# A token tower on one core: GpSimd's head transfers behind block 1's transposes, ScalarE's copies of blocks 1 and 5 and the scale of the recurrent weights in other places

## The chip, the cores and the metric

The kernel runs on one core of one Trainium2 chip. The metric is the device time of one launch in microseconds (us). The engines are called PE (TensorE), ACT (ScalarE), DVE (VectorE), POOL (GpSimd) and SP (SyncE, which here only issues DMA transfers).

## What is computed

32 sequences of 256 token ids pick rows of 512 values from a table of 32000. An attention-like layer and a ternary feed-forward layer are each added to them.

```python
h = table[x]                                   # rows 31996.. come from the extra table
n = layernorm(h)
ct = concat([shift_by_one(n), n], -1)
z = sigmoid(relu(ct @ W_act.T))                # pairs (re, im)
mag = sqrt(re*re + im*im); m = cummax(mag, time)
kv = running_complex_product((re / m, im / m), time)
r = sigmoid(relu(ct @ W_rec.T))
h = h + (kv @ W_val.T) * r ** 4
x_q = ternary(layernorm(h)); w = ternary(weight) + rram_variation
h = h + x_q @ w.T
```

## The kernel before

The 8192 tokens are worked in 16 blocks of 512 (two sequences each). Even and odd positions of a sequence are kept apart: the product with W_act for both is built of a shared even part E and two differences, D3 for the odd and D1 for the even rows. Every operand is split into two float16 halves, hi and lo, and each product is three products of halves.

For a block, in order of the work:
- POOL gathers four tiles of 128 rows into one of five slots of `h` (`gather`), by DMAs whose descriptors it writes itself; DVE takes their statistics (`norm_stats`), POOL the inverse deviation (`inverse_std`), DVE the bias (`norm_bias`).
- ACT writes the normed odd and even rows (`norm_odd`, `norm_even`) and the hi halves (`x_hi`), DVE the lo halves (`x_lo`) and the differences; SP moves odd rows on by a row (`shift`) and issues six DMA transposes in the order E hi, E lo, D3 hi, D3 lo, D1 hi, D1 lo (`x_transposes`, L206).
- PE makes the act product (L344): first E for both halves of the channels (`act_shared`), then D3 and D1 (`act_rest`). Between them ACT copies E's bank to the odd rows' bank (`act_copy`, L536); D3 of a half waits for its copy. `act_shared` also waits for the gate sigmoids of the block before.
- ACT and DVE turn z into kv: sigmoids, squares, logarithms, four groups of scans on DVE (L838), exponential (`modulus_exp`), arctangent, reduction of the angle (L965 to L971), sines, the parts (L978), the hi half `kv_hi` on ACT and the lo half `kv_lo` on DVE (L985, L993).
- PE multiplies kv with the value weights (`val_product`, L432), makes the recurrent product (L405, with a copy of its own, L541, and the gate sigmoids L646), and the feed-forward product of the block two before (L446).

Blocks overlap: while PE is in block i, ACT and DVE prepare block i + 1 and finish block i - 1. The order on each engine is written out by hand: blocks 0 to 3 line by line, the rest in a loop from 4 to 15. Every engine works through its own list in order, and a wait holds all that stands behind it. Semaphores tie the lists together.

The head also prepares four weights. Each gets a scale from its largest absolute value: DVE reduces it, a small PE matmul against ones spreads it (`bound`, L380), DVE makes a power of two of it (`weight_scale`, four small operations at L851 to L858), ACT writes the hi half (`weight_hi`, L499) and DVE the lo half, the remainder (`weight_lo`, L864). POOL adds the two taps of the recurrent weights (L305). The load of w_ffn goes to slot 4 of `h`, that of w_var to the buffer of the value weights, both issued by POOL; each may start only when the lo half of what lay there is done (`s_wlo`). Slots 2 to 4 of `h` hold the recurrent weights at first, so the gathers of blocks 2 and 3 wait for them too.

POOL's main loop before the change runs over the blocks: at i = 0 the load of w_ffn, `gather(2)`, `inverse_std(2)`; at i = 1 the load of w_var, `gather(3)`, `plain_std(0)`, `inverse_std(3)`; at i = 2 `gather(4)`, and so on.

Of the kernel before, what the change touches and what calls it, by code (L numbers as in the profile page):

```python
# [60 lines left out]
def tower_kernel(nc, ids, table, w_act, w_val, w_rec, w_ffn, w_var, steps, out):  # L61
    with ExitStack() as ctx:
# [56 lines left out]
        def by_k(flat):  # L119

            return flat.rearrange("p (k c) -> p k c", k=KT)
# [58 lines left out]
        def has(j):  # L180

            return 0 <= j < NBLK
# [83 lines left out]
        @block.gpsimd  # L266
        def _(pool):
            def gather(j):

                for t in (0, 2, 1, 3) if j == 0 else range(TT):  # L270
                    pool.indirect_dma_start(  # L271
                        h[:, j % SLOTS, t, :], None, table,
                        bass.IndirectOffsetOnAxis(ap=rows[:, TT * j + t:TT * j + t + 1], axis=0),
                    ).then_inc(s_first[t] if j == 0 else s_gath[j % SLOTS], 16)

            def inverse_std(j):
                pool.wait_ge(s_ve[0], j + 1)
                pool.wait_ge(s_xo, 2 * j)
                pool.wait_ge(s_xe, 2 * j)
                pool.tensor_tensor(rstd[:, :], ve[0][:, :], half[:, 0, :], ALU.pow).then_inc(s_rstd, 1)  # L280

            def plain_std(j):
                pool.wait_ge(s_ve[1], j + 1)
                pool.tensor_tensor(std[:, :], ve[1][:, :], half[:, 1, :], ALU.pow).then_inc(s_std, 1)  # L284

            pool.memset(xs[:, :, :], 0.0).then_inc(s_zero, 1)
            pool.memset(half[:, 0, :], -0.5).then_inc(s_const, 1)
            pool.memset(half[:, 1, :], 0.5).then_inc(s_const, 1)
            pool.wait_ge(s_const, 2)
            pool.tensor_tensor(std[:, :], half[:, 1, :], half[:, 1, :], ALU.pow).then_inc(s_woken, 1)  # L290
            pool.wait_ge(s_ids, 16)
            gather(0)
            for k in range(KT - 1):
                pool.wait_ge(s_wact[k], 16)
                pool.tensor_tensor(by_k(act_sum)[:, k, :], two_tap(act_nat)[:, k, 0, :], two_tap(act_nat)[:, k, 1, :],
                                   ALU.add).then_inc(s_tap, 1)
            pool.wait_ge(s_ve_even, 1)
            pool.tensor_tensor(rstd[:, 0:TT:2], ve[0][:, 0:TT:2], half[:, 0, 0:TT:2], ALU.pow).then_inc(s_rstd_even, 1)
            pool.wait_ge(s_ve[0], 1)
            pool.tensor_tensor(rstd[:, 1:TT:2], ve[0][:, 1:TT:2], half[:, 0, 1:TT:2], ALU.pow).then_inc(s_rstd, 1)  # L300
            gather(1)
            for k in range(KT):
                pool.wait_ge(s_wrec[k], 16)
            pool.wait_ge(s_lo[D1], 1)
            pool.tensor_tensor(by_k(rec_sum), two_tap(rec_nat)[:, :, 0, :], two_tap(rec_nat)[:, :, 1, :],  # L305
                               ALU.add).then_inc(s_wsum[1], 1)
            inverse_std(1)

            for i in range(NBLK):
                if i == 0:  # L310
                    pool.wait_ge(s_wlo[REC_W], 3)
                    pool.dma_start(by_k(ffn_nat), w_ffn.rearrange("(k p) c -> p k c", p=P)).then_inc(s_wffn, 16)
                if i == 1:
                    pool.wait_ge(s_wlo[VAL_W], 1)
                    pool.dma_start(by_k(var_nat), w_var.rearrange("(k p) c -> p k c", p=P)).then_inc(s_wvar, 16)
                if i == 2:
                    pool.wait_ge(s_sign, 2)
                if has(i + 2):
                    if has(i - 3):
                        pool.wait_ge(s_out, 16 * (i - 2))  # L320
                    gather(i + 2)
                if has(i - 1):
                    plain_std(i - 1)
                if has(i + 2):
                    inverse_std(i + 2)
            for t in range(TT):
                pool.wait_ge(s_ve[1], LAST + t + 1)
                pool.tensor_tensor(std[:, t:t + 1], ve[1][:, t:t + 1], half[:, 1, t:t + 1], ALU.pow)\
                    .then_inc(s_std, 1)
# [162 lines left out]
        def _(act):  # L492
# [38 lines left out]
            def act_copy(i, p):  # L531

                act.wait_ge(s_ashare, 2 * i + p + 1)
                if i == 0:
                    act.wait_ge(s_marked, p + 1)
                act.activation(bank[5 + 2 * p][:, :], bank[4 + 2 * p][:, :], ACT.Copy).then_inc(s_acopy, 1)  # L536
# [162 lines left out]
            tangent(0)  # L699
            arctangent(0)  # L700
            act_copy(1, 0)
            act.wait_ge(s_sc[VAL_W], 4)
            weight_hi(VAL_W, wval[0][:, :, :], by_k(val_nat))
            act_copy(1, 1)
            act.preload_act_table_set("natural_log_exp_and_others")
            modulus_exp(0)
            pair_sines(0)

            for r in range(PAIRS):
# [71 lines left out]
            kv_hi(3)  # L781

            for i in range(4, NBLK):
                if has(i + 1):
                    norm_odd(i + 1)
                if i > 4:
                    act_copy(i, 0)
                if has(i + 1):
                    norm_even(i + 1)
                if i > 4:  # L790
                    act_copy(i, 1)
                    kv_hi(i - 1)
                if has(i + 1):
                    x_hi(i + 1, E)
                squares(i - 1)
                z_sigmoid(i, 0)
                z_sigmoid(i, 1)
                if has(i + 1):
                    x_hi(i + 1, D3)
                z_sigmoid(i, 2)  # L800
                if has(i + 1):
                    x_hi(i + 1, D1)
                z_sigmoid(i, 3)
                z_square(i)
                if i == 4:
                    rec_copy(i, 0)
                logarithms(i)
                if 4 < i < LAST:
                    rec_copy(i, 0)
                if i < LAST:  # L810
                    rec_copy(i, 1)
                modulus_exp(i)
                act.preload_act_table_set("sigmoid_and_others")
                if i == LAST:
                    rec_copy(i, 0)
                tangent(i)
                if i == LAST:
                    rec_copy(i, 1)
                arctangent(i)
                if i < LAST:  # L820
                    for n in range(TT):
                        rec_sigmoid(i, n)
                sines(i)
# [8 lines left out]
        def _(dve):  # L832
# [292 lines left out]
            rec_chunk(3)  # L1125
            dve.wait_ge(s_chunk[1], KT)
            largest(amax[:, REC_W:REC_W + 1], chunk_max[:, 1, :], s_amax[REC_W])
            weight_lo(ACT_W, 4, wact[1][:, D1, :, :], two_tap(act_nat)[:, :, 0, :], wact[0][:, D1, :, :])
            weight_scale(REC_W)

            two_tap_lo(REC_W, 0, wrec, rec_nat, rec_sum)
            norm_stats(1)
# [214 lines left out]
```

## Time and profile before

| | us |
|---|---|
| median of 3 runs | 835.78 |
| lowest, highest run | 831.68, 840.86 |
| the profiled execution | 834.48 |
| its span, first to last instruction | 832.6 |
| PE busy | 789.0 |
| DVE busy | 722.6 |
| ACT busy | 575.6 |
| POOL busy | 146.9 |

Line numbers of the form L344 are lines of the kernel before. Rows of a timeline give the start and the length in us, then engine, line, operation, what is written from what, shape and count; the bracket at the end is the idle time of that engine ahead of the row and what ended it. Matmul ends are modelled, so a row of several matmuls ends a little after the next one starts. PEclk is the clock that TensorE was granted, as a share of its upper level of 2.4 GHz; half is the lower level of 1.2 GHz.

### The profile page before, as it was taken

How to read it: one execution, taken by the hardware profiler on the slowest of the kernel's cores; microseconds unless marked ns; L12 is line 12 of the kernel's file. 1: busy time of each engine (PE TensorE's matmuls, PEld its weight loads, DVE VectorE, ACT ScalarE, POOL GpSimd, SP SyncE). 2: the span in 40 equal slices, each digit the busy share in tenths (PEclk: the TensorE clock that was granted, in tenths of full speed). 3: DMA queues.
4: the chain of work that ended last, by engine and by line, in shares of the span. 5: the costliest groups of instructions: out<-in, count | busy, mean ns of one | idle time of the engine just before them, and what ended most of it. 6: DMA issues, size and time to landing. Idle time of an engine off the chain costs nothing.

```text
span 832.6 us, 12339 instructions
## 1 busy us (share of the span) xinstructions
PE 789.0 (95%) x4746; PEld 467.2 (56%) x4746; DVE 722.6 (87%) x1161; ACT 575.6 (69%) x580; POOL 146.9 (18%) x114
## 2 busy tenths in 40 slices
PE   0888898999999899999999999999999999999998
PEld 0736464474745647466474746647474654747443
DVE  5898898989989898888889888888988888895897
ACT  3497886777685858677685867768586776856660
POOL 6440303003121302003020200202020020000001
PEclk9998999999999999999999999999999999999999
DMA  8846341429390815527090552709155280803023
GB/s 275 187 95 109 113 90 51 89 39 174 56 219 10 200 28 129 100 79 149 1 218 10 129 100 79 149 1 197 31 134 94 81 147 1 178 1 76 1 76 126
DMA packets 152090, 83.74 MB, mean 101 GB/s; under 512 B 138352, under 2 KB 138480, under 8 KB 152032
## 3 DMA queue, kind: packets, MB, share of 16 engines
q1 hardware_dynamic: 145280, 61.99, 35.6%
q0 software_dynamic: 5664, 18.88, 9.0%
q10 hardware_dynamic: 1088, 2.10, 0.7%
q8 instruction: 37, 0.61, 0.3%
q14 instruction: 21, 0.17, 0.1%
HBM read 24.28 MB, written 16.78 MB: 49 GB/s over the span
## 4 chain that ended last, share of the span: by engine, by line
PE 63%; DVE 5%; ACT 3%; issue 1%; DVEq 0%; ACTq 0%
PE bank L344 20%; PE bank L405 19%; PE bank L432 14%; PE bank L446 10%; DVE chain L838 2%; ACT chain L598 0%; DVE chain L978 0%; DVE h L1010 0%; DVE r L1002 0%; DVE chain L969 0%; DVE stats L1023 0%; DVE kv_lo L993 0%; DVE chain L944 0%; ACT chain L624 0%; ACT chain L621 0%
## 5 line engine op out<-in xcount | busy, mean ns | idle before, releaser
L344 PE MATMUL bank<-xT_hi,wact_hi 128*128 128x256 f16 x768 | 117.0, 278 | 17.1 <-DMA xT_hi<-x_hi 13.0
L271 POOL DMA_INDIRECT h<-table,rows x64 | 97.1, 1517 | 147.3 <-DMA out<-h 131.6
L344 PE MATMUL bank<-xT_lo,wact_hi 128*128 128x256 f16 x768 | 116.1, 277 | 0.0
L344 PE MATMUL bank<-xT_hi,wact_lo 128*128 128x256 f16 x768 | 115.1, 275 | 0.0
L432 PE MATMUL bank<-wval_hi,kv_hi 128*128 128x512 f16 x256 | 97.8, 382 | 5.7 <-DVE kv_lo L993 5.7
L405 PE MATMUL bank<-wrec_lo,xT_hi 128*128 128x512 f16 x384 | 98.6, 379 | 1.6 <-DVE wrec_lo L864 1.6
L405 PE MATMUL bank<-wrec_hi,xT_hi 128*128 128x512 f16 x384 | 98.6, 379 | 1.4 <-ACT bank L541 0.8
L405 PE MATMUL bank<-wrec_hi,xT_lo 128*128 128x512 f16 x384 | 98.5, 379 | 0.0
L432 PE MATMUL bank<-wval_lo,kv_hi 128*128 128x512 f16 x256 | 97.7, 382 | 0.0
L432 PE MATMUL bank<-wval_hi,kv_lo 128*128 128x512 f16 x256 | 97.6, 381 | 0.0
L446 PE MATMUL bank<-wffn_hi,q 128*128 128x512 f16 x256 | 97.0, 379 | 0.0
L446 PE MATMUL bank<-wffn_lo,q 128*128 128x512 f16 x256 | 97.0, 379 | 0.0
L344 PEld LDWEIGHTS bank<-xT_hi,wact_hi 128*128 128x128 f16 x768 | 76.2, 100 | 31.0 <-DMA xT_hi<-x_hi 8.5
L344 PEld LDWEIGHTS bank<-xT_lo,wact_hi 128*128 128x128 f16 x768 | 76.4, 100 | 9.9
L344 PEld LDWEIGHTS bank<-xT_hi,wact_lo 128*128 128x128 f16 x768 | 75.8, 99 | 9.3
L838 DVE TENSOR_TENSOR_SCAN chain<-chain 128x256 f32<-128x256 f32 x128 | 77.9, 670 | 0.5
L284 POOL TENSOR_TENSOR std<-ve,half 128x4 f32<-128x4 f32 x15 | 16.6, 1109 | 340.0 <-DVE ve L1031 340.0
L646 ACT ACTIVATE r<-bank,unscale 128x512 f32<-128x512 f32 x64 | 41.1, 681 | 37.2 <-PE bank L405 35.8
L405 PEld LDWEIGHTS bank<-wrec_lo,xT_hi 128*128 128x128 f16 x384 | 37.4, 98 | 47.4 <-DVE wrec_lo L864 2.6
L405 PEld LDWEIGHTS bank<-wrec_hi,xT_hi 128*128 128x128 f16 x384 | 37.3, 98 | 47.2 <-ACT chain L552 1.4
L405 PEld LDWEIGHTS bank<-wrec_hi,xT_lo 128*128 128x128 f16 x384 | 37.6, 98 | 45.3
L541 ACT ACTIVATE bank<-bank 128x512 f32<-128x512 f32 x32 | 18.6, 582 | 61.8 <-PE bank L405 61.8
(123 smaller groups left out, 1376.6 us busy)
## 6 DMA issues: line engine op xcount, KB each, us to landing
out<-h SPq DMA_DIRECT2D x15, 1024.0 KB, 5.5
xs<-xo SPq DMA_DIRECT2D x16, 448.0 KB, 3.5
chain<-w_act SPq DMA_DIRECT2D x4, 512.0 KB, 6.4
h<-w_rec ACTq DMA_DIRECT2D x4, 512.0 KB, 6.3
h<-table,rows POOLq DMA_INDIRECT x64, 7.4
q<-w_val SPq DMA_DIRECT2D x1, 1024.0 KB, 6.2
h<-w_ffn POOLq DMA_DIRECT2D x1, 1024.0 KB, 7.6
q<-w_var POOLq DMA_DIRECT2D x1, 1024.0 KB, 6.2
```

What stands on the lines that cost most here:

```text
L271: pool.indirect_dma_start(h[:, j % SLOTS, t, :], None, table, bass.IndirectOffsetOnAxis(ap=rows[:, TT * j + t:TT * j + t + 1], axis=0),).t ...
L284: pool.tensor_tensor(std[:, :], ve[1][:, :], half[:, 1, :], ALU.pow).then_inc(s_std, 1)
L344: ins = pe.matmul(dst.rearrange("p (s t) -> p s t", s=NSEQ), wact[a][:, kind, k, c * P:(c + 1) * P], xT[i % 2][b][:, kind, :, k, :], start ...
L405: ins = pe.matmul(bank[4 + 2 * s + e][:, :], xT[i % 2][a][:, kind, s, k, :], wrec[b][:, kind, k, :], start=(kind == E and n == 0), stop=(k ...
L432: ins = pe.matmul(bank[t + 4 * (j == LAST)][:, :], kv[a][:, k // 2, k % 2, t * P:(t + 1) * P], wval[b][:, k, :], start=(n == 0), stop=(n = ...
L446: ins = pe.matmul(bank[t + 4 * (j == LAST)][:, :], qT[:, t, k, :], wffn[b][:, k, :], start=(n == 0), stop=(n == 2 * KT - 1))
L541: act.activation(bank[5 + 2 * s][:, :], bank[4 + 2 * s][:, :], ACT.Copy).then_inc(s_rcopy, 1)
L646: act.activation(r4[:, t, :], bank[4 + t][:, :], ACT.Sigmoid, scale=unscale[:, REC_W:REC_W + 1]).then_inc(s_rsig, 1)
L838: dve.tensor_tensor_scan(dst[:, p, 1, cols], data0[:, p, 0, cols], step_row[:, :] if data1 is None else data1[:, p, cols], initial, op0, o ...
```

## The change

On POOL, block 0's turn of the loop now waits until both halves of block 1's last transposed operand (D1) have landed, and only then loads w_ffn and gathers block 2; the load of w_var and the gather of block 3 come in the same turn, ahead of `inverse_std(2)`. On ACT, in block 1, the table load and the exponential of block 0 and the second bank copy stand ahead of the value weights' hi half. In block 5 both bank copies stand ahead of the norm of block 6; later blocks keep their order. On DVE the scale of the recurrent weights stands ahead of the last remainder of the act weights.

```diff
             for i in range(NBLK):
                 if i == 0:
                     pool.wait_ge(s_wlo[REC_W], 3)
+                    for a in range(2):
+                        pool.wait_ge(s_xT[D1][a], 32)
                     pool.dma_start(by_k(ffn_nat), w_ffn.rearrange("(k p) c -> p k c", p=P)).then_inc(s_wffn, 16)
-                if i == 1:
+                    gather(2)
                     pool.wait_ge(s_wlo[VAL_W], 1)
                     pool.dma_start(by_k(var_nat), w_var.rearrange("(k p) c -> p k c", p=P)).then_inc(s_wvar, 16)
+                    gather(3)
                 if i == 2:
                     pool.wait_ge(s_sign, 2)
-                if has(i + 2):
+                if i >= 2 and has(i + 2):
...
             act_copy(1, 0)
+            act.preload_act_table_set("natural_log_exp_and_others")
+            modulus_exp(0)
+            act_copy(1, 1)
             act.wait_ge(s_sc[VAL_W], 4)
             weight_hi(VAL_W, wval[0][:, :, :], by_k(val_nat))
-            act_copy(1, 1)
-            act.preload_act_table_set("natural_log_exp_and_others")
-            modulus_exp(0)
             pair_sines(0)
...
             for i in range(4, NBLK):
+                if i == 5:
+                    act_copy(i, 0)
+                    act_copy(i, 1)
                 if has(i + 1):
                     norm_odd(i + 1)
-                if i > 4:
+                if i > 5:
                     act_copy(i, 0)
                 if has(i + 1):
                     norm_even(i + 1)
+                if i > 5:
+                    act_copy(i, 1)
                 if i > 4:
-                    act_copy(i, 1)
                     kv_hi(i - 1)
...
             largest(amax[:, REC_W:REC_W + 1], chunk_max[:, 1, :], s_amax[REC_W])
+            weight_scale(REC_W)
             weight_lo(ACT_W, 4, wact[1][:, D1, :, :], two_tap(act_nat)[:, :, 0, :], wact[0][:, D1, :, :])
-            weight_scale(REC_W)
```

POOL's list in the head, before, from the sum of the recurrent weights' taps (L305) to the first `plain_std`; L271 is a gather of four tiles, L280 the inverse deviation:

```order
L305 TENSOR_TENSOR h<-h 128x2048
L280 TENSOR_TENSOR rstd<-ve,half 128x4
L312 DMA h<-w_ffn 128x4x512
L271 DMA h<-table,rows 128x512 x4
L280 TENSOR_TENSOR rstd<-ve,half 128x4
L315 DMA q<-w_var 128x4x512
L271 DMA h<-table,rows 128x512 x4
L284 TENSOR_TENSOR std<-ve,half 128x4
```

The same place in the changed kernel:

```order
L305 TENSOR_TENSOR h<-h 128x2048
L280 TENSOR_TENSOR rstd<-ve,half 128x4
L314 DMA h<-w_ffn 128x4x512
L271 DMA h<-table,rows 128x512 x4
L317 DMA q<-w_var 128x4x512
L271 DMA h<-table,rows 128x512 x4
L280 TENSOR_TENSOR rstd<-ve,half 128x4
L284 TENSOR_TENSOR std<-ve,half 128x4
```

The inverse deviation of block 2 moved behind the second load and block 3's gather; the wait for the transposes, which is no row of its own, sits on the first load.

ACT's list around block 5, before, from the third sine operation of block 4; L503 is the norm of block 6, L536 the bank copy, L569 `kv_hi`:

```order
L624 ACTIVATE chain<-chain,half_pi 128x2x512
L626 ACT_TABLE_LOAD
L503 ACTIVATE xo<-h,nbias,rstd 128x512 x2
L536 ACTIVATE bank<-bank 128x512
L503 ACTIVATE xe<-h,nbias,rstd 128x512 x2
L536 ACTIVATE bank<-bank 128x512
L569 ACTIVATE kv_hi<-chain 128x2048
```

The same place in the changed kernel, whose lines are numbered three higher:

```order
L627 ACTIVATE chain<-chain,half_pi 128x2x512
L629 ACT_TABLE_LOAD
L539 ACTIVATE bank<-bank 128x512 x2
L506 ACTIVATE xo<-h,nbias,rstd 128x512 x2
L506 ACTIVATE xe<-h,nbias,rstd 128x512 x2
L572 ACTIVATE kv_hi<-chain 128x2048
```

Both copies moved ahead of the norm.

## Rows read from the trace of the kernel before

**Rows 1.** Busy time by stretch: stretch, length, PE, PEld, DVE, ACT, POOL, PEclk, DMA

```profile
131.78:136.00 4.22, 4.22 (x12) 1.56 (x13) 4.15 (x15) 2.39 (x4) 1.98 (x2) 0.60 0.00 0
...
272.70:276.00 3.30, 3.28 (x17) 2.39 (x18) 3.30 (x7) 3.30 (x4) 0.00 (x0) 0.54 0.76 240
276.00:770.00 494.00, 494.00 (x3042) 297.41 (x3041) 424.26 (x685) 351.18 (x352) 75.98 (x55) 1.00 0.45 96
```

**Rows 2.** Timeline of PE: start, length, operation, count, idle time before it and releaser

```profile
37.08 0.28 PE L380 MATMUL bank<-amax,ones 128*128 128x1 f32 x2
...
40.72 1.91 PE L344 MATMUL bank<-xT_hi,wact_lo 128*128 128x256 f16 x16
...
66.09 1.01 PE L344 MATMUL bank<-xT_hi,wact_hi 128*128 128x256 f16 x4 [4.92 <-DMA xT_hi<-x_hi]
...
86.43 0.39 PE L432 MATMUL bank<-wval_hi,kv_hi 128*128 128x512 f16 x1 [2.12 <-DVE kv_lo L993]
...
131.78 0.38 PE L432 MATMUL bank<-wval_hi,kv_hi 128*128 128x512 f16 x1 [2.88 <-DVE kv_lo L993]
...
182.24 0.39 PE L432 MATMUL bank<-wval_hi,kv_hi 128*128 128x512 f16 x1
...
272.72 1.04 PE L344 MATMUL bank<-xT_hi,wact_hi 128*128 128x256 f16 x4 [3.73 <-ACT bank L536]
```

**Rows 3.** Timeline of SP's queue: the first transpose of block 1

```profile
54.95 1.39 SPq L206 DMA_TRANSPOSE xT_hi<-x_hi  x1
```

**Rows 4.** DMA issues from 159 to 170 us: what, queue, count, median us to landing

```profile
xT_hi<-x_hi SPq DMA_TRANSPOSE x3, 3.2
```

**Rows 5.** Timeline of ACT, blocks 0 to 2 and block 5

```profile
60.41 1.27 ACT L646 ACTIVATE r<-bank,unscale 128x512 f32<-128x512 f32 x2
...
71.24 0.58 ACT L536 ACTIVATE bank<-bank 128x512 f32<-128x512 f32 x1 [4.49 <-PE bank L344]
...
78.13 0.63 ACT L633 ACTIVATE chain<-chain 128x512 f32<-128x512 f32 x1
...
118.32 0.58 ACT L536 ACTIVATE bank<-bank 128x512 f32<-128x512 f32 x1 [2.04 <-PE bank L344]
...
270.67 1.52 ACT L503 ACTIVATE xo<-h,nbias,rstd 128x512 f32<-128x512 f32 x2 [1.27 <-DVE nbias L895]
```

**Rows 6.** Timeline of DVE, weights and blocks 1 to 4

```profile
35.02 4.47 DVE L864 SCALAR_TENSOR_TENSOR wact_lo<-chain,wscale,wact_hi 128x2048 f16<-128x2048 f32 x1
...
42.14 2.35 DVE L864 SCALAR_TENSOR_TENSOR wrec_lo<-h,wscale,wrec_hi 128x2048 f16<-128x2048 f32 x1 [2.14 <-ACT wrec_hi L499]
...
59.10 1.22 DVE L929 TENSOR_TENSOR xe<-xs,xe 128x1024 f32<-128x1024 f32 x1
...
64.88 1.21 DVE L910 TENSOR_TENSOR x_lo<-xe,x_hi 128x1024 f16<-128x1024 f32 x1
...
74.02 0.69 DVE L971 TENSOR_SCALAR chain<-chain 128x1024 f32<-128x1024 f32 x1
...
89.58 2.47 DVE L882 BATCH_NORM_STATS2 stats<-h 128x6 f32<-128x512 f32 x4
...
124.14 2.35 DVE L978 SCALAR_TENSOR_TENSOR chain<-chain 128x1024 f32<-128x1024 f32 x2
...
179.89 2.29 DVE L985 TENSOR_TENSOR kv_lo<-chain,kv_hi 128x2048 f16<-128x2048 f32 x1 [2.10 <-ACT kv_hi L569]
...
277.41 2.29 DVE L985 TENSOR_TENSOR kv_lo<-chain,kv_hi 128x2048 f16<-128x2048 f32 x1
```

**Rows 7.** Timeline of POOL: the third gather of block 2

```profile
57.61 5.20 POOL L271 DMA_INDIRECT h<-table,rows  x1 [0.30 <-issue]
```

**Rows 8.** The page: costliest groups (count, busy us, mean ns), DMA issues (us to landing)

```profile
L271 POOL DMA_INDIRECT h<-table,rows x64 | 97.1, 1517 | 147.3 <-DMA out<-h 131.6
...
h<-table,rows POOLq DMA_INDIRECT x64, 7.4
```

## The prediction, made before the changed kernel had run

> **What bounds the kernel now.** I read the busy time by stretch first, then the waits of TensorE (PE) in order of time, then what ScalarE (ACT), VectorE (DVE), GpSimd (POOL) and the DMA queue of SyncE (SP) did before each wait. From 276 to 770 us PE is busy for all of 494 us [rows 1]: there it is the bound, and an edit before 276 is worth exactly what it lets PE arrive earlier at that stretch. Ahead of it PE stands still at four places [rows 2]: 4.92 us at 66.09 for a transposed tile of block 1, 2.12 at 86.43 and 2.88 at 131.78 for kv_lo (block 0's, block 1's), 3.73 at 272.72 for ACT's bank copy of block 5. After the two longest of the last three the granted clock is down: 0.60 from 131.78 to 136 and 0.54 from 272.7 to 276 [rows 1], near the lower level of 1.2 GHz, so 4.22 x 0.40 = 1.7 us and 3.3 x 0.46 = 1.5 us of work are lost. After the 2.12 us wait the first product takes its full-speed time; 2.88 us, as far as these rows go, is where it begins.
>
> The wait at 66.09 is that of the transpose issued at 54.95, which took 11 us [rows 2, 3]; later, with no POOL transfer about, such transposes take 3.2 us [rows 4]. It is handed on: ACT, in its program order, stands 4.49 us at its first copy of block 1 [rows 5], the sines begin only at 78.13, and kv_lo of block 0 ends at 86.4. At block 5 ACT's copies stand behind the norm of block 6, whose bias DVE gives at 270.67, though ACT had been free since 270.67 - 1.27 = 269.4 [rows 5].
>
> **The scale of the recurrent weights (DVE).** Before, the 128x2048 weight remainder at 35.02 took 4.47 us, not the 2.35 of the same shape at 42.14, and only then came the scale [rows 6]. Now DVE waits for the bound's matmul (37.08 + 0.28 = 37.4 [rows 2]), makes the scale by 38.0, and the remainder runs 38.05 to 40.4 if what slowed it (GpSimd's sum of the recurrent weights) is over by then; if not, it ends 0.9 to 2.1 us later still. PE asks for it at 40.72 [rows 2], so the cover is 0.3 us. The next remainder starts at 40.4, not 42.14: DVE gains 1.74 us. ACT gains less, since its z sigmoids wait for that remainder and for PE's third product: about 0.85. Bounds: 0 and 1.74; I take 1.74 on DVE, 0.85 on ACT.
>
> **GpSimd waits for block 1's transposes.** The first transpose is issued at 54.1 and lands 3.2 later, at 57.3. PE is then held by the gate sigmoids instead (ACT row at 60.41, ends 61.68, less 0.85: 60.85) and by the second pair, 0.4 us. ACT reaches its first copy at 71.24 - 4.49 - 0.85 = 65.9, when the product is there. Then, in the new order: copy 0.55, table 1.3, exponential 1.07 (the modulus scan, with DVE 1.74 earlier, is done by then), second copy 0.6, value weights 2.0, table 1.3: 72.7. The angle comes from DVE at 74.71 - 1.74 = 72.95 [rows 6]. So the sines begin at 72.95, 5.2 us earlier, and kv_lo of block 0 ends 5.2 earlier, at 81.2. The exchange of exponential, copy and value weights is worth about 0.3 us of it; the value weights aren't asked for before 72.9 (DVE's remainder), so the move costs nothing.
>
> **What queues behind that wait.** The last transpose of block 1 lands at about 69.1 (its source, DVE's row at 64.88, ends 66.1 - 1.74 = 64.35 [rows 6]; it is issued last of three in a row, at some 65.9, and takes 3.2). POOL then issues a load, block 2's four gathers, a load, block 3's four gathers, and only then the inverse deviation of block 2, which before stood ahead of the last five. A gather holds POOL 1.52 us in the mean and 0.30 between [rows 7, 8]. The fourth one starts at 69.1 + 1.1 + 3 x 1.82 = 75.7 and lands 7.4 later [rows 8]: 83.1; block 2's statistics want it at 89.58 - 5.2 = 84.4 [rows 6]. POOL is through with all eight at 69.1 + 2.3 + 14.5 = 85.9; its power is due when the statistics end, 84.4 + 2.47 + 0.4 = 87.3. Both covers are thin, 1.3 us. Bounds: no cost, and 2.3 to 6 us if one or two gathers are held like that at 57.61, 5.20 us [rows 7]. I take none, by the mean. The first load is asked for after kv_lo of block 0, at 81.2, 12 us behind its issue.
>
> On that row: the held gather lies beside a run of two-input DVE operations, such as the one at 59.10 [rows 6]. The Trainium skill, "SBUF — State Buffer", section "Who interferes with whom", says that a VectorE operation with two SBUF inputs gets in the way only of a GpSimd instruction that reads SBUF, and that what starves descriptor writing is VectorE's two-port modes. By it tensor_tensor runs would hold no gather and the sum stays at 827; by the row they do, and the sum goes to some 830. I lean on the row, and therefore give that case its own chance below.
>
> **From there to block 5.** PE's 144 matmuls of block 1 at 0.11 us each (16 in some 1.75, by the row at 40.72 [rows 2]) end at 60.85 + 0.4 + 15.8 = 77.1, and PE waits 4.1 us until 81.2: longer than 2.88, so I charge a clock loss of 1.7 us as at 131.78. PE is then 3.5 us ahead, not 5.2. ACT's second copy of block 2, which waits for PE (118.32 [rows 5]), and the sines behind it come 3.5 earlier, at an end of 119.7; DVE, 4.9 ahead after waiting 0.3 us for gate inputs, would be free for the parts (124.14 [rows 6]) at 119.2. So kv_lo of block 1 comes 4.4 us earlier, at 127.2; had the clock stayed up, 5.2. PE ends block 2's product at 131.78 - 2.88 - 3.5 = 125.4 and waits 1.8 us: under 2.12, so the 1.7 us of slow clock at 131.78 go. That lead ends at 182.24: PE starts there just as kv_lo of block 2 is ready (179.89 + 2.29 = 182.18 [rows 2, 6]), which comes by DVE and ACT alone, 4.4 earlier. From there all three are 4.4 ahead.
>
> **ACT's copies of block 5.** ACT is free at 269.4 - 4.4 = 265.0, copies at once (0.58), PE goes on at 265.6 instead of 272.72: 7.1. Its stop shrinks to 1.0 us (it came to it at 269.0 - 4.4 = 264.6) and the 1.5 us of slow clock go: 8.6. Both copies, 1.1 us, fit the 1.27 us that ACT stood before the norm at 270.67 [rows 5], so nothing behind them is later. What is late next is kv_lo of block 4: 277.41 + 2.29 - 4.4 = 275.3 [rows 6], wanted when PE's other 96 matmuls are done, at 265.6 + 10.5 = 276.1. A cover of 0.8 us, else it takes back what exceeds it.
>
> **Sum.** 4.4 + (7.1 - 4.4) + 1.5 = 8.6 us. The profiled execution took 834.5 us (span 832.6 and 1.9 around it): 825.9. The median of the three runs shown is 1.3 above it, so I say 827.
>
> **Rivals.**
> GpSimd late: one or two of the eight gathers held for 5.20 us, in a stretch where DVE does the angle, the value weights' remainder and the parts without a break. POOL is through at 89.6 to 93.2 instead of 85.9, block 2's bias 2.3 to 6 us late, of which 0.8 (5.2 - 4.4) is hidden; PE's wait at kv_lo of block 1 passes 2.88 us again. Gain 3.4 to 7.1; about 830 to 832, I say 830. For it: rows 7. Against: the mean over all 64. 0.23.
>
> The transposes stay slow, since it was not POOL's transfers that slowed them: the first lands at 54.1 + 11 = 65.1. The sines come 1.3 earlier; 1.3 + 2.7 + 1.5 = 5.5: about 830. Against it: 3.2 us [rows 4] with the same sources and sizes. 0.14.
>
> Slower: GpSimd starves. Place: the same eight gathers, ahead of block 2's inverse deviation. If each took the 5.20 us of the one row, POOL would be through at 69.1 + 2.3 + 8 x 5.5 = 115.4, block 2's bias 28 us late, and the kernel at about 853. It is slower by over 1% from a mean of 3.9 us a gather (33.7 us for eight). The page's mean of 1.52 is far from it: 0.06.
>
> **How the numbers follow.** The forecast gets 0.57, its own range being 824 to 830 (0.8 more if the clock holds at 81, 1 to 2 less if a stop of under 2.12 us drops it). About 1% (8.4 us, under 827.4) is what a measurement of this kernel can tell from no change, and the forecast lies on that line: a little over half of it, 0.33, falls below, with 0.05 from the two milder rivals in their best cases; 0.38 in all. Slower by over 1% has its 0.06. The rest, 0.56, is within 1%. The three runs shown lie 9 us apart, so the range is 820 to 834: both mild rivals are in it, and the slower one is out.
>
> **What would show it.** In the changed profile: the first transpose of block 1 lands within 4 us and PE's 4.92 us wait is gone; ACT doesn't stand at its first copy of block 1; kv_lo of block 0 ends near 81; PE stops about 4 us there and has the low clock after it, and has none after kv_lo of block 1; POOL's inverse deviation of block 2 starts by 88; PE's stop at block 5 is near 1 us, and from there to the end nothing has changed. I'd be wrong if block 2's statistics or bias wait for POOL by several us, if the remainder at 38 still takes 4.5 us and PE waits for it, or if PE stops anew at kv_lo of block 4.

## The result, and the profile after

| | before | after |
|---|---|---|
| median of the runs, us | 836.97 (4 runs) | 826.66 (4 runs) |
| lowest, highest | 831.68, 840.86 | 824.82, 829.02 |
| the profiled execution | 834.48 | 826.87 |
| its span | 832.6 | 825.1 |

The ratio is 0.9875, with a 95% interval from 0.9834 to 0.9916: the changed kernel is faster, by 10.3 us between the medians and by 7.6 us between the two profiled executions.

In the changed file PE and ACT lines stand 3 further down (the act product is L347, the value product L435, `act_copy` L539), DVE's 7 (the remainder is L871, `kv_lo` of the first blocks L1000); POOL's loads are L314 and L317, its gather stays L271. First the waits of PE: what it waited for, us in total, times, the longest.

```profile
PE bank L435 <- DVE kv_lo L1000: 7.2, 3, 4.4
PE bank L347 <- DMA xT_hi<-x_hi: 5.3, 1, 5.3
...
PE bank L347 <- ACT r L649: 2.1, 2, 1.8
...
PE bank L347 <- ACT bank L539: 1.1, 1, 1.1
```

The one wait for a transposed tile that is left (5.3 us) is block 0's, which the change doesn't touch. The timeline of PE has the rows that answer to [rows 2]:

```profile
37.10 0.28 PE L383 MATMUL bank<-amax,ones 128*128 128x1 f32 x2
...
61.02 0.61 PE L347 MATMUL bank<-xT_hi,wact_hi 128*128 128x256 f16 x4 [1.81 <-ACT r L649]
...
81.74 0.61 PE L435 MATMUL bank<-wval_hi,kv_hi 128*128 128x512 f16 x1 [4.40 <-DVE kv_lo L1000]
...
128.27 0.38 PE L435 MATMUL bank<-wval_hi,kv_hi 128*128 128x512 f16 x1 [2.11 <-DVE kv_lo L1000]
...
178.76 0.39 PE L435 MATMUL bank<-wval_hi,kv_hi 128*128 128x512 f16 x1 [0.63 <-DVE kv_lo L992]
...
266.56 0.61 PE L347 MATMUL bank<-xT_hi,wact_hi 128*128 128x256 f16 x4 [1.06 <-ACT bank L539]
```

At block 1's act product ACT's gate sigmoids end the wait now, not a DMA. The value products of blocks 0, 1 and 2 begin 4.7, 3.5 and 3.5 us earlier, block 5's restart 6.2. The busy time by stretch shows the clock (columns as in [rows 1]):

```profile
81.00:86.00 5.00, 4.26 (x11) 1.47 (x12) 4.23 (x6) 3.52 (x5) 3.53 (x3) 0.50 0.85 308
127.00:132.00 5.00, 3.73 (x18) 1.75 (x19) 4.93 (x17) 2.52 (x4) 1.45 (x2) 1.00 0.00 0
260.00:268.00 8.00, 6.94 (x64) 5.90 (x62) 7.56 (x16) 6.21 (x8) 1.01 (x1) 1.00 0.00 1
268.00:763.00 495.00, 495.00 (x3049) 298.05 (x3047) 428.71 (x693) 355.14 (x356) 77.20 (x55) 1.00 0.48 97
```

The granted clock is at its lower level behind the stop at 81.74, and at 1.00 behind block 1's `kv_lo` and at block 5, where before it was 0.60 and 0.54. From 268 us on PE is busy without a gap, as before. SP's queue and the DMA issues from 50 to 95 us answer to [rows 3, 4]:

```profile
54.24 1.77 SPq L206 DMA_TRANSPOSE xT_hi<-x_hi  x1
```

```profile
xT_hi<-x_hi SPq DMA_TRANSPOSE x3, 3.1
```

ACT, in the order of [rows 5]:

```profile
65.95 0.58 ACT L539 ACTIVATE bank<-bank 128x512 f32<-128x512 f32 x1
...
73.45 0.63 ACT L636 ACTIVATE chain<-chain 128x512 f32<-128x512 f32 x1 [0.85 <-DVE chain L978]
...
265.92 1.07 ACT L539 ACTIVATE bank<-bank 128x512 f32<-128x512 f32 x2
267.18 1.52 ACT L506 ACTIVATE xo<-h,nbias,rstd 128x512 f32<-128x512 f32 x2 [0.19 <-DVE nbias L902]
```

The first copy has no wait (4.49 before), the sines begin 4.7 us earlier, and block 5's two copies fill the gap ahead of the norm, of which 0.19 us is left. DVE and POOL, for [rows 6] and [rows 7]:

```profile
37.42 0.16 DVE L858 TENSOR_SCALAR amax_pos<-bank 128x1 f32<-128x1 f32 x1 [4.43 <-PE bank L383]
...
37.94 2.34 DVE L871 SCALAR_TENSOR_TENSOR wact_lo<-chain,wscale,wact_hi 128x2048 f16<-128x2048 f32 x1
...
72.72 0.69 DVE L978 TENSOR_SCALAR chain<-chain 128x1024 f32<-128x1024 f32 x1
...
79.32 2.36 DVE L1000 TENSOR_TENSOR kv_lo<-chain,kv_hi 128x1024 f16<-128x1024 f32 x2 [1.19 <-ACT kv_hi L581]
...
125.78 2.35 DVE L1000 TENSOR_TENSOR kv_lo<-chain,kv_hi 128x1024 f16<-128x1024 f32 x2
...
273.93 2.29 DVE L992 TENSOR_TENSOR kv_lo<-chain,kv_hi 128x2048 f16<-128x2048 f32 x1
```

```profile
70.06 0.88 POOL L314 DMA_DIRECT2D h<-w_ffn  x1 [23.16 <-DMA xT_lo<-x_lo]
...
73.88 2.62 POOL L271 DMA_INDIRECT h<-table,rows  x1 [0.30 <-issue]
...
81.67 2.22 POOL L271 DMA_INDIRECT h<-table,rows  x1 [0.30 <-issue]
...
87.92 1.95 POOL L280 TENSOR_TENSOR rstd<-ve,half 128x4 f32<-128x4 f32 x1 [2.78 <-DVE ve L894]
```

The remainder takes 2.34 us, not 4.47, but DVE stands 4.43 us for PE's small matmul before it. POOL stood 23 us behind the new wait, and was still 2.78 us early for block 2's inverse deviation.

### The profile page after: what moved, and what is told of

Read it like the earlier page. It is cut to its first block, busy times and chain, and to the rows that moved or that the text cites. A ratio compares the mean times of both kernels' runs of the same rounds, so it can differ in the third digit from the quotient of the medians.

```text
span 825.1 us, 12340 instructions
## 1 busy us (share of the span) xinstructions
PE 787.5 (95%) x4746; PEld 465.9 (56%) x4746; DVE 720.6 (87%) x1161; ACT 575.9 (70%) x580; POOL 147.7 (18%) x114
## 4 chain that ended last, share of the span: by engine, by line
PE 63%; DVE 5%; ACT 3%; issue 1%; DVEq 0%; ACTq 0%
PE bank L347 20%; PE bank L408 19%; PE bank L435 14%; PE bank L449 10%; DVE chain L845 2%; ACT chain L601 0%; DVE h L1017 0%; DVE r L1009 0%; DVE chain L976 0%; DVE stats L1030 0%; DVE kv_lo L1000 0%; DVE chain L951 0%; ACT chain L627 0%; ACT chain L624 0%; DVE chain L941 0%
## 5 line engine op out<-in xcount | busy, mean ns | idle before, releaser
L347 PE MATMUL bank<-xT_hi,wact_hi 128*128 128x256 f16 x768 | 115.4, 276 | 8.4 <-DMA xT_hi<-x_hi 5.3
L271 POOL DMA_INDIRECT h<-table,rows x64 | 97.3, 1520 | 146.3 <-DMA out<-h 130.5
L347 PE MATMUL bank<-xT_lo,wact_hi 128*128 128x256 f16 x768 | 115.4, 276 | 2.8 <-DMA xT_lo<-x_lo 2.8
L347 PE MATMUL bank<-xT_hi,wact_lo 128*128 128x256 f16 x768 | 114.4, 274 | 0.0
L435 PE MATMUL bank<-wval_hi,kv_hi 128*128 128x512 f16 x256 | 98.0, 383 | 7.8 <-DVE kv_lo L1000 7.2
L435 PE MATMUL bank<-wval_lo,kv_hi 128*128 128x512 f16 x256 | 98.0, 383 | 0.0
L435 PE MATMUL bank<-wval_hi,kv_lo 128*128 128x512 f16 x256 | 98.0, 383 | 0.0
L347 PEld LDWEIGHTS bank<-xT_hi,wact_hi 128*128 128x128 f16 x768 | 75.5, 99 | 21.5 <-DMA xT_hi<-x_hi 5.4
L347 PEld LDWEIGHTS bank<-xT_lo,wact_hi 128*128 128x128 f16 x768 | 75.7, 99 | 12.9 <-DMA xT_lo<-x_lo 3.5
L347 PEld LDWEIGHTS bank<-xT_hi,wact_lo 128*128 128x128 f16 x768 | 75.6, 98 | 9.1
```

The lines of the kernel that those rows point to most:

```text
L271: pool.indirect_dma_start(h[:, j % SLOTS, t, :], None, table, bass.IndirectOffsetOnAxis(ap=rows[:, TT * j + t:TT * j + t + 1], axis=0),).t ...
L347: ins = pe.matmul(dst.rearrange("p (s t) -> p s t", s=NSEQ), wact[a][:, kind, k, c * P:(c + 1) * P], xT[i % 2][b][:, kind, :, k, :], start ...
L435: ins = pe.matmul(bank[t + 4 * (j == LAST)][:, :], kv[a][:, k // 2, k % 2, t * P:(t + 1) * P], wval[b][:, k, :], start=(n == 0), stop=(n = ...
```

## The experiments

All times below are medians. So that the parts can be set apart, this table gives, for the profiled execution of each kernel, where the head's first matmul (of the bound of w_act), the end of the recurrent weights' remainder, the value products of blocks 0 and 1 and the restart at block 5 stand, in us from the span's start. In hi_first the value products begin with their first halves, which need no `kv_lo`.

| kernel | first matmul | remainder ends | value 0 | value 1 | block 5 | span |
|---|---|---|---|---|---|---|
| before | 15.00 | 44.49 | 86.43 | 131.78 | 272.72 | 832.6 |
| after | 13.58 | 42.54 | 81.74 | 128.27 | 266.56 | 825.1 |
| changed_again | 13.75 | 41.69 | 80.88 | 126.62 | 264.89 | 823.4 |
| pool_alone | 14.24 | 43.41 | 82.30 | 129.06 | 269.99 | 831.2 |
| block5_alone | 13.17 | 43.27 | 92.63 | 138.02 | 276.28 | 834.8 |
| scale_alone | 13.82 | 40.77 | 90.21 | 135.64 | 276.57 | 836.7 |
| without_scale | 14.04 | 43.08 | 81.85 | 128.05 | 266.32 | 824.8 |
| scale_back | 15.01 | 43.59 | 82.17 | 128.78 | 267.05 | 825.5 |
| loads_late | 13.36 | 40.32 | 79.54 | 125.27 | 263.52 | 822.0 |
| gathers_late | 13.97 | 42.69 | 83.71 | 129.45 | 267.71 | 826.2 |
| clock_kept | 13.24 | 41.03 | 80.34 | 125.60 | 263.87 | 822.4 |
| hi_first | 13.21 | 41.07 | 76.67 | 122.20 | 264.87 | 823.3 |
| combined_two | 13.17 | 39.70 | 79.01 | 124.38 | 262.65 | 821.1 |
| combined_three | 14.06 | 41.96 | 80.12 | 125.41 | 263.68 | 822.2 |

The first matmul alone lies between 13.17 and 15.01 us. Nothing ahead of it differs between the kernels: the head scatters by 1.8 us from one execution to the next, and before's profiled execution was one of the late ones.

### Each part alone

**pool_alone** is the change without ACT's and DVE's parts. **block5_alone** moves only ACT's copies of block 5; those of block 1 stay. **scale_alone** moves only the scale:

```diff
             largest(amax[:, REC_W:REC_W + 1], chunk_max[:, 1, :], s_amax[REC_W])
+            weight_scale(REC_W)
             weight_lo(ACT_W, 4, wact[1][:, D1, :, :], two_tap(act_nat)[:, :, 0, :], wact[0][:, D1, :, :])
-            weight_scale(REC_W)
```

> Only GpSimd's part of the change, the rest as before. Theory (each part's gain passes through kv_lo of block 0 and of block 1): PE's 4.9 us wait for the transposed tile of block 1 goes, but the angle of block 0 comes when it did (74.7), so kv_lo of block 0 ends 2.5 to 3 us earlier (83.5 to 84 instead of 86.4), PE has the low clock after it, and the stop of 3.7 us at block 5 stays; 2 to 3 us faster, ratio 0.997. Rival (GpSimd is late with block 2's inverse deviation): no gain or a loss, and DVE stands for some us before block 2's bias.

> Only ACT's two copies of block 5 moved, the rest as before. Theory: nothing changes before 269 us; PE goes on 2.7 us earlier, stops some 1 us instead of 3.7, and the 1.5 us of low clock go: 4.1 us faster, ratio 0.995. Rival (PE is stopped anew at kv_lo of block 4 or at the copy of block 6): 2 us or less.

> Only the scale of the recurrent weights moved on DVE, the rest as before. Theory: the remainder at 35 us takes 2.35 us instead of 4.47 as it starts after GpSimd's sum; DVE is 1.7 to 1.9 us earlier, but POOL's transfers start earlier with it, the first transpose of block 1 still takes about 11 us, and PE still waits for it: 0.5 to 1.5 us faster, within noise of nothing. Rival (the scale is worth its 1.7 us by itself): kv_lo of block 0 ends 1.7 us earlier.

Measured: pool_alone 830.13 us, ratio 0.9909 (0.9875 to 0.9944); block5_alone 831.23, 0.9938 (0.9905 to 0.9971); scale_alone 840.12, 1.0025 (0.9993 to 1.0057). The three departures from 1 add up to 0.0128; all parts together made 0.0125, each with an interval of some 0.003 to 0.004 to either side. pool_alone gained 6.1 us on the 836.25 of the kernel before beside it, where 2 to 3 were expected; the 0.5 to 1.5 us of scale_alone didn't show; block5_alone came out near its 0.995. ACT's exchange in block 1 was never run alone. Counted from the remainder's end, value 0 comes at 38.89 us in pool_alone, which lacks it, and at 38.77 and 38.58 in without_scale and scale_back below, which have it: 0.1 to 0.3 us.

PE's timeline in pool_alone, at block 0's `kv_lo` and at block 5:

```profile
82.30 0.61 PE L435 MATMUL bank<-wval_hi,kv_hi 128*128 128x512 f16 x1 [5.30 <-DVE kv_lo L996]
...
269.99 1.03 PE L347 MATMUL bank<-xT_hi,wact_hi 128*128 128x256 f16 x4 [3.73 <-ACT bank L539]
```

The tile's wait is gone and block 5's stop is as it was. In block5_alone it is the other way round; its timelines of PE and SP, and the transpose issued at 55.01 by tile:

```profile
70.45 1.01 PE L344 MATMUL bank<-xT_hi,wact_hi 128*128 128x256 f16 x4 [10.48 <-DMA xT_hi<-x_hi]
...
276.28 0.61 PE L344 MATMUL bank<-xT_hi,wact_hi 128*128 128x256 f16 x4 [1.06 <-ACT bank L536]
```

```profile
55.01 2.45 SPq L206 DMA_TRANSPOSE xT_hi<-x_hi  x1
57.50 5.63 SPq L206 DMA_TRANSPOSE xT_lo<-x_lo  x1
63.17 6.64 SPq L206 DMA_TRANSPOSE xT_hi<-x_hi  x1
```

```profile
DMA to landing us min/median/max: 15.3/15.3/15.3
```

From 4.92 us before, the wait for the tile has become 10.48 here and 10.29 in scale_alone (landing 15.1 us after the issue), though neither edit touches GpSimd or SP's transfers. So it is no fixed price: the same transposes beside the same transfers land after 11 to 15 us. POOL's load was issued 1.06 us ahead of the first transpose before (53.89 and 54.95), 2.33 us ahead in block5_alone and 2.30 in scale_alone, and before's third gather took 5.20 us, theirs 1.26. Which of these makes the wait shorter, no run shows. block5_alone's ten runs lie in two groups, seven at 829.8 to 832.5 and three at 836.6 to 837.8, the profiled one in the upper. The 4.92 us in the profile of before was a mild case of that wait, and its run one of the shorter ones. This is where the miss of pool_alone comes from: from the remainder's end to value 0 it takes 38.89 us and before 41.94, the 3 us expected; block5_alone takes 49.36 and scale_alone 49.44, over 10 us more than pool_alone.

Block 5's part can be read free of that. From value 1 to the restart before and pool_alone take 140.9 us, every kernel with the early copies 138.3 (but for hi_first, whose value 1 begins sooner): 2.65 us. From the restart to the end before takes 559.9 and pool_alone 561.2, those with the copies 558.5: 1.3 to 2.7 us of low clock saved. Together 4.0 to 5.3.

### The scale

**without_scale** and, in more runs, **scale_back** are the changed kernel with the scale back behind the remainder, the diff above reversed.

> The whole change but for DVE's scale. Theory: the angle of block 0 is the bound of the sines and stays at 74.7, so kv_lo of block 0 ends some 1.4 to 1.7 us later than in the changed kernel (83 to 83.4 instead of 81.7), and the time lies about 1.5 us above the changed kernel's: 6 us under the kernel before, ratio 0.993. Rival (the scale's lead is lost anyway at the moved row's wait for xs, 0.5 us, or later): the same time as the changed kernel.

> The changed kernel with the scale of the recurrent weights back behind the last remainder of the act weights, as in without_scale, taken again in more runs because single executions differ by 1 to 2 us ahead of that remainder. Theory one, the edit is worth the 0.85 us that was forecast for ScalarE: about 827.2 us beside the 826.2 to 826.7 of the changed kernel, and the remainder of the recurrent weights ends 29 us or more after the head's first matmul, against 27 to 28 with the edit. Rival, vector engine and TensorE only change places in waiting for each other there and it is worth nothing: 826.3 within 0.4 us, and 28 us.

Measured: 827.95 us in 4 runs, ratio 0.9884 (0.9845 to 0.9923), and 827.58 in 6, 0.9878 (0.9832 to 0.9925). DVE in scale_back:

```profile
34.12 4.47 DVE L871 SCALAR_TENSOR_TENSOR wact_lo<-chain,wscale,wact_hi 128x2048 f16<-128x2048 f32 x1
...
41.24 2.35 DVE L871 SCALAR_TENSOR_TENSOR wrec_lo<-h,wscale,wrec_hi 128x2048 f16<-128x2048 f32 x1 [2.14 <-ACT wrec_hi L502]
```

The slow remainder is back. GpSimd's sum ran there from 31.93 to 36.44, and the remainder ended at 38.59, 2.15 us behind it: as though it had begun when the sum ended. The Trainium skill, "SBUF — State Buffer", section "Who interferes with whom", says that a VectorE operation with two SBUF inputs and a GpSimd instruction that reads SBUF get in each other's way; here the traces agree, 4.47 us beside the sum and 2.34 clear of it.

With the edit the recurrent remainder ends 5.44 us behind the small matmul of the recurrent weights (after: 37.10 and 42.54; changed_again 36.25 and 41.69), without it 5.4 to 7.4 (block5_alone: 37.87 and 43.27; scale_back: 37.47 and 43.59; before 37.08 and 44.49). So DVE gains 0 to 2.0 us: in block5_alone the slow remainder was over at 37.18, ahead of the small matmul, so the order can hardly have mattered. What reaches value 0, counted from the same matmul, is less: 44.64 and 44.63 with the edit, 45.35 and 44.70 without (the matmul of without_scale stands at 36.50), 0.1 to 0.7 us. The medians of all ten runs on each side are 826.3 and 827.65, 1.3 us apart, while either ten lie over 4 to 5 us; the ratios to the kernel before beside them, 0.9875 and 0.9873 against 0.9884 and 0.9878, are 0.3 to 0.9 us apart, well inside their intervals. By its median scale_back sides with the 0.85 us; by its trace, where the remainder ends 28.6 us behind the first matmul, it lies between the two theories. A gain of at most some 1 us is what remains likely, and none isn't excluded.

### Which of GpSimd's transfers slow the transposes

**loads_late** gives the gathers of block 2 back their early place and leaves the loads (and block 3's gathers) behind the wait; **gathers_late** the reverse (the second diff):

```diff
                     pool.wait_ge(s_wlo[REC_W], 3)
+                    gather(2)
                     for a in range(2):
                         pool.wait_ge(s_xT[D1][a], 32)
                     pool.dma_start(by_k(ffn_nat), w_ffn.rearrange("(k p) c -> p k c", p=P)).then_inc(s_wffn, 16)
-                    gather(2)
```

```diff
+                    pool.dma_start(by_k(ffn_nat), w_ffn.rearrange("(k p) c -> p k c", p=P)).then_inc(s_wffn, 16)
                     for a in range(2):
                         pool.wait_ge(s_xT[D1][a], 32)
-                    pool.dma_start(by_k(ffn_nat), w_ffn.rearrange("(k p) c -> p k c", p=P)).then_inc(s_wffn, 16)
                     gather(2)
```

> The changed kernel, but block 2's gather goes out at its old place (behind the recurrent weights' lo half, some 52 us) and only the loads wait for block 1's transposes. Theory (any megabyte that POOL has in flight beside the transposes delays them): the first transpose of block 1 takes 4 to 8 us instead of 3.2, PE waits up to 3 us for it, kv_lo of block 0 ends 0 to 2 us later than in the changed kernel, ratio 0.989 to 0.991. Rival (it is the gathers of rows that hold the transposes, not the load): it takes 10 us or more, PE waits 5 to 10 us as before, ratio 0.994 to 0.997.

> The changed kernel, but the load of w_ffn goes out at its old place and only block 2's gather waits for the transposes (the second load and block 3's gather stay behind it). Theory (any megabyte counts): the first transpose takes 4 to 8 us, PE waits 0 to 3 us, ratio 0.988 to 0.991. Rival (the gathers alone hold the transposes): it takes 3.2 to 4 us and all else is as in the changed kernel, ratio 0.9875.

Measured: 825.48 us, ratio 0.9855 (0.9806 to 0.9903), and 826.06, 0.9854 (0.9813 to 0.9896). The first transpose of block 1 landed 4.7 us after its issue beside the four gathers and 7.6 beside the load, against 3.1 to 3.5 with neither and 11 to 15 with both. Only the load's case reaches PE, here in gathers_late; counted from the remainder's end, value 0 comes at 41.0 us there, 1.8 later than in after:

```profile
62.14 0.60 PE L347 MATMUL bank<-xT_hi,wact_hi 128*128 128x256 f16 x4 [2.77 <-DMA xT_hi<-x_hi]
```

The busy time from 55 to 66 us, in block5_alone (both) and in gathers_late (the load alone); the last two numbers are the busy share of the DMA engines and GB/s:

```profile
55.00:66.00 11.00, 4.96 (x25) 2.38 (x23) 8.90 (x11) 10.93 (x12) 3.16 (x3) 0.92 1.04 187
```

```profile
55.00:66.00 11.00, 7.60 (x41) 4.42 (x40) 8.58 (x11) 10.93 (x12) 0.00 (x0) 0.90 0.83 169
```

With both kinds in flight the DMA engines are full, with one they have some room. So, by one trace of each, it is GpSimd's transfers together that make the long wait, the load more than the gathers. The gathers' own move gains nothing here: counted from the remainder's end, value 0 comes at 39.2 us in loads_late as in after.

### The stop at block 0's `kv_lo`

**clock_kept** puts sixteen matmuls whose result nobody reads into PE's 4.4 us stop:

```diff
+                if i == 1:
+                    for n in range(16):
+                        pe.matmul(bank[3][:, :], xT[1][0][:, D1, 0, n % KT, :], wrec[0][:, D1, n % KT, :],
+                                  start=True, stop=True)
                 if has(i - 1):
                     pe.wait_ge(s_kvlo, 2 * i)
```

> The changed kernel with 16 more matmuls of 512 columns on PE, whose result nobody reads, between block 1's first product and the wait for kv_lo of block 0 (3.5 us, within the 4.4 us that PE stands there). Theory (the low clock after that stop makes PE, and through ACT's copy of the recurrent product kv_lo of block 1, later): block 0's value product takes 10.4 us instead of 12.9, ACT's 2.4 us wait at that copy goes, and from PE's start on kv_lo of block 0 to its start on that of block 1 it is 45.4 us instead of 46.5; about 1 us less in all. Rival (DVE's own work sets kv_lo of block 1): 46.5 us as in the changed kernel, no gain.

Measured: 824.13 us, ratio 0.9842 (0.9797 to 0.9886). PE's timeline and the stretches behind the two value products:

```profile
75.66 3.62 PE L474 MATMUL bank<-wrec_hi,xT_hi 128*128 128x512 f16 x16
80.34 0.39 PE L435 MATMUL bank<-wval_hi,kv_hi 128*128 128x512 f16 x1 [1.06 <-DVE kv_lo L1004]
...
125.60 0.38 PE L435 MATMUL bank<-wval_hi,kv_hi 128*128 128x512 f16 x1 [2.83 <-DVE kv_lo L1004]
```

```profile
80.34:91.00 10.66, 10.66 (x50) 4.88 (x51) 8.80 (x17) 9.87 (x10) 5.05 (x3) 1.00 0.44 153
125.60:130.00 4.40, 4.40 (x21) 2.04 (x22) 4.33 (x15) 2.44 (x4) 2.12 (x2) 1.00 0.00 0
```

The clock stays at its upper level, and value 1 follows value 0 after 45.26 us, against 46.53 in after and 45.74 in changed_again. So the low clock behind that stop costs 0.5 to 1.3 us. It doesn't cost the 2.5 us that PE loses (5.00 us at 0.50), since at value 1 PE waits for DVE again, 2.83 us instead of 2.11.

**hi_first** lets the value products of blocks 0 and 1 begin with the products that need only `kv_hi`, `kv_lo`'s coming last, and loads the sigmoids' table behind block 0's `kv_hi` instead of ahead of it.

> The changed kernel with two more edits: PE makes the products with kv_hi of blocks 0 and 1 as soon as kv_hi of a pair is there and those with kv_lo last, and ACT's table load behind the first sines stands behind kv_hi of block 0 instead of ahead of it. Theory: kv_hi and with it kv_lo of block 0 come 1.2 us earlier by the table load; PE stands only 1 us ahead of block 0's value product, keeps its clock, and kv_lo of block 1 comes another 1.1 us earlier; some 2 us less than the changed kernel, ratio 0.985. Rival (DVE's list from 84 us on is full, so that only the first 1.2 us pass on): 1.2 us less, ratio 0.986.

Measured: 825.34 us, ratio 0.9855 (0.9809 to 0.9902). Value 0 began at 76.67, and both stops for `kv_lo` were gone. Of the 2 us expected 0.8 to 1.3 came, by the medians. A new stop came, in PE's timeline and by stretch:

```profile
141.25 1.89 PE L408 MATMUL bank<-wrec_hi,xT_hi 128*128 128x512 f16 x4 [3.33 <-ACT bank L565]
```

```profile
141.20:146.00 4.80, 4.75 (x12) 1.73 (x13) 4.80 (x10) 3.87 (x6) 0.00 (x0) 0.50 0.01 3
```

PE was so far ahead that it stood 3.33 us for ACT's copy of block 2 and lost its clock there; block 5 came 1.0 us later than in clock_kept. The wait had only moved on.

### Together

**combined_two** is clock_kept with loads_late's early gather; **combined_three** also moves the table load of hi_first; **changed_again** is the changed kernel beside them.

> The changed kernel as it stands, beside the two that follow, so that they are compared on the same chip. Both theories: 826.7 us, the median shown for it, within 1.5 us.

> The changed kernel with the sixteen unread matmuls of clock_kept ahead of block 0's value product, and with the gather of block 2 issued ahead of the wait for block 1's tiles, as in loads_late. Theory one, the two gains are of separate places (the clock behind the stop; GpSimd's sum of block 0 and the loads out of the way): clock_kept stood at 824.1 and loads_late at 825.5 where the changed kernel had 826.7, so about 823 us, the value product of block 0 at full clock, 45.3 us from it to that of block 1. Rival, the gain of loads_late was only the head's scatter (its first product of the recurrent weights began early): then 824.1 as clock_kept, and the time from the head's first matmul to the value product of block 0 is 67 to 68 us as in the changed kernel, not 66.

> As combined_two, and ScalarE loads the table of the sigmoids behind block 0's first key and value halves in place of ahead of them. Theory one, the remainder of block 0's keys and values waits for ScalarE's first halves, and in hi_first these came 1.2 us earlier: the value product of block 0 begins 1.2 us earlier than in combined_two, and the end comes 0.8 to 1.2 us earlier, about 822 us. Rival, the vector engine is the later one there or ScalarE's sigmoids of block 1 come 1.3 us later behind the table load and hold the recurrent product or the gates of block 1: then the product begins earlier and block 1's no earlier, and the time is that of combined_two within 0.5 us.

Measured: 826.16, 823.67 and 824.37 us; ratios 0.9873 (0.9829 to 0.9917), 0.983 (0.9786 to 0.9874) and 0.984 (0.9794 to 0.9885). combined_two is the best of all, 2.5 us under the changed kernel beside it, and no better than clock_kept's 824.13 by more than the scatter. It began early in the head: value 0 came 65.8 us behind the first matmul, as the first theory wanted. But from the remainder's end to value 0 it takes 39.31 us, as clock_kept (39.31) and changed_again (39.19) do. So the early gather adds nothing, and the rival is right about its cause.

In combined_three `kv_lo` follows the parts without waiting for ACT; DVE's timeline:

```profile
77.52 2.54 DVE L1004 TENSOR_TENSOR kv_lo<-chain,kv_hi 128x1024 f16<-128x1024 f32 x2
```

Counted from the remainder's end value 0 comes at 38.16 us, 1.15 earlier than in combined_two, and from there to the end both take 742.1. The trace shows the gain that was expected; the medians don't. It is half of what the two heads differ by: combined_three's remainder ended 2.3 us later. PE's fillers ended just behind `kv_lo` there, so the next gain at this place needs fewer of them.

In combined_two the 2.83 us stop at value 1 was followed by the low clock (timeline of PE, and the stretch):

```profile
124.38 0.58 PE L435 MATMUL bank<-wval_hi,kv_hi 128*128 128x512 f16 x1 [2.83 <-DVE kv_lo L1004]
```

```profile
124.40:127.40 3.00, 3.00 (x8) 1.07 (x9) 2.95 (x11) 2.37 (x4) 1.00 (x1) 0.56 0.00 0
```

Even so value 1 to block 5 took 138.27 us, as everywhere with the early copies: DVE and ACT, not PE, set block 2's `kv_lo`.

## Why the prediction was right, step by step

**The scale.** The step's own times came out: the remainder at 37.94 (38.05 forecast), the next at 40.20 (40.4). How much of the 1.94 us to before's 42.14 is the edit isn't settled: before's first matmul stood 1.42 us later than after's, but the small matmuls of the recurrent weights stand at 37.08 and 37.10. Over the traces the edit gives DVE 0 to 2.0 us and value 0 0.1 to 0.7. The 0.85 for ACT lies above that.

**GpSimd's wait.** Right in mechanism and size. The first transpose landed after 3.1 us (3.2), PE went on at 61.02 (60.85), ACT reached its copy at 65.95 (65.9), the sines came at 73.45 (72.95), `kv_lo` of block 0 ended at 81.68 (81.2). The angle was 1.3 us earlier rather than 1.74, which is the half microsecond that is missing. What the step didn't see is that 4.92 us was a mild case of the wait: in other executions it is over 10.

**What queues behind it.** Right. POOL was through at 85.1 (85.9), and its power began at 87.92 after a wait for DVE. Gathers were held, but for 2.62 and 2.22 us, not 5.20, and the cover swallowed that. By the Trainium skill, "SBUF — State Buffer", section "Who interferes with whom", a VectorE operation with one SBUF input holds GpSimd only in a two-port mode. The gather at 81.67 lay beside such a one (its tensor_scalar ran from 81.60 to 82.82) and the one at 73.88 beside a two-input remainder (73.33 to 75.67). These rows show both kinds beside held gathers, and don't say which held them, nor that VectorE did: each, like the one of 5.20 us before, is the third gather behind a load on the same queue.

**From there to block 5.** Right in mechanism, wrong in size. The clock loss was put at 1.7 us from the stretch at 131.78; behind the longer stop it was 2.5 in after (5.00 us at 0.50), and 1.7 in changed_again (5.12 us at 0.67). `kv_lo` of block 1 came at 128.13, not 127.2, a gain of 3.5 and not 4.4: 0.5 was missing from the angle on, and between values 0 and 1 the low clock took 1.2 us, where the prediction had charged 0.8. In changed_again value 1 came 5.2 us earlier than before. That PE would wait about 1.8 us there without losing its clock was right: 2.11 us, at 1.00. The prediction took 2.88 us as the place where the clock goes; block5_alone and scale_alone kept it there behind 2.91 and 2.98. Nor does that loss reach block 5: from value 1 to the restart it is 140.94 us before, with it, and 140.93 in scale_alone, without.

**Block 5.** Right: 2.65 us beyond the earlier gain (2.7 forecast), a stop of 1.06 us (1.0), and 1.34 us of clock (1.5). `kv_lo` of block 4 ended at 276.22, and PE, at 277.05 by then, had no wait: the cover of 0.8 us held.

**The sum.** 8.6 us were forecast between profiled executions and 7.6 came; 0.9 of the missing 1.0 is the gain at block 1's `kv_lo`. That the median met the forecast (826.66 against 827) is luck: the 1.3 us that were added for the median of before weren't there after, whose profiled execution lies at the median, and they made up for the missing 1.0. That the medians lie 10.3 us apart, more than the sum's 8.6, fits its having been worked out from a mild case of the wait. Before's executions scatter upward, and the change took most of that away: 4.2 us between the extremes after, 9.2 before. That it is the tile's wait that scatters fits pool_alone, whose five runs lie within 4.0 us, while the ten each of block5_alone and scale_alone lie over 8.0 and 7.9; the wait itself is read in three traces only.

**The rivals.** GpSimd late: not seen, 2.78 us to spare. (Its gain of 3.4 to 7.1 us would have meant 829 to 832 by the prediction's own 835.8, not 830 to 832.) Transposes slow for another reason: excluded by pool_alone, loads_late and gathers_late. GpSimd starving: not seen, its gathers have a mean of 1.52 us.

## What to carry to other kernels

A DMA wait that one profile shows is one draw: look at its spread over executions, since removing it also removes its tail. Small tiles that PE wants next should not share the DMA engines with a megabyte that is wanted 12 us later; one wait on the issuing engine's own list is enough, if what stands behind it has the slack. When PE must stop anyway, work that nobody reads can hold its clock, but what that gains is only what the next wait leaves of it, and pulling PE further ahead may just move the stop.

## What was not expected of the hardware

The Trainium skill, "DMA: Bandwidth & Descriptors", section "Queues, rings and completion order", says that each DMA engine takes turns between its queues, packet by packet. If packets took equal time, two busy queues would make a transfer about twice as long: 3.2 us would become some 6.4, an estimate from that rule. 4.7 and 7.6 us beside one kind of transfer are of that order; 11 to 15.3 us beside both are not. But packets don't take equal time here. The DMA queues of before from 50 to 80 us (queue, packets, MB, share of the 16 engines' time), SP's first, then POOL's:

```profile
q1 hardware_dynamic: 6494, 2.09, 45.0%
q0 software_dynamic: 592, 2.10, 31.2%
```

In the mean a packet of POOL's took 7.6 times as long as one of SP's. So turns by packet leave room for far more than a doubling; that they are what makes 11 to 15.3 us, no run here shows.

SP's own issue of a transpose also stretches: the third one takes 1.24 us in after and 6.64 in block5_alone, so that the queue behind it is late too.

The length of a stop alone doesn't decide what clock follows it. Ahead of the value products of blocks 0 and 1, 2.12 us and less kept 1.00, and 3.24 (gathers_late, 0.57 in the 4 us behind it) and more lost it. In between, 2.83 in clock_kept, 2.91 in block5_alone and 2.98 in scale_alone were followed by 1.00, but 2.83 in combined_two, 2.84 in combined_three and 2.88 before by 0.56, 0.64 and 0.60. block5_alone's value 1 (timeline of PE, and the stretch):

```profile
138.02 0.38 PE L432 MATMUL bank<-wval_hi,kv_hi 128*128 128x512 f16 x1 [2.91 <-DVE kv_lo L997]
```

```profile
138.02:142.00 3.98, 3.98 (x19) 1.84 (x20) 3.91 (x15) 2.40 (x4) 1.74 (x2) 1.00 0.00 0
```
